# A four-layer graph network on eight cores: first transfers regrouped, aggregations by pairs of source chunks, and new instruction orders

### What is the reference?

```python
# layer 0: convolution along the nodes, messages by distance, GRU gates
h = relu(bn1(conv1(x.T)))                      # 1 tap
x_conv = relu(bn2(conv2(h)) + x.T).T           # 17 taps
s = x @ w_se.T + b_se                          # 3 columns
A = exp(-dist(s, s)) * adj
x_nmp = A @ relu(x @ w_msg.T + b_msg)
gi, gh = [x_conv, x_nmp] @ w_ih.T + b_ih, x @ w_hh.T + b_hh
r, z = sigmoid(gi_r + gh_r), sigmoid(gi_z + gh_z)
x = ln(x + (1 - z) * tanh(gi_n + r * gh_n) + z * x)
# layer 1: attention weights, normalized by degree on both sides
A = adj * sigmoid(leaky(x @ W_q) @ leaky(x @ W_k).T * 128**-0.5)
d = A.sum(-1) ** -0.5
x = ln(x + d[:, None] * A * d[None, :] @ leaky(x @ W_lin + b_lin))
# layer 2: hyperbolic aggregation
x = ln(x + project(expmap0(adj @ logmap0(x))))
# layer 3: graph convolution, A_hat = adj + identity, degree-normalized
x = ln(x + relu(A_norm @ (x @ W.T + b) * mask))
```

### Which lines change?

It does these things.

- Parameters and mask are stored in front of the message and first-convolution weights, and come in one transfer (`FIRST`), which is issued first. Of the factor weights only 44 columns are sent, and GpSimd sets the remaining 84 columns of their two parts to zero.
- X of graph 0 comes in two halves, X of both graphs is split in halves, and `messages` and `first_conv` work by halves. The odd weights come in two transfers, the sum weights are prepared in two parts.
- The second warm-up group has 2 matmuls in place of 6; of the later warm-ups, 16 in all as before, some stand elsewhere.
- Aggregations of layers 1 and 2 take two source chunks for both output chunks of a half, and then the other two; that of layer 3 is issued chunk by chunk, and so is `summed_messages`.
- The inverse root of the attention degrees is computed by halves, the gate biases in steps of their own.
- All engines have new orders.

```diff
-            load_x(0)
             load_first_weights()
+            load_first_x(0)
+            load_first_x(1)
             load_x(1)
-            load_parameters()
             load_biases()
-            load_odd_weights()
+            load_odd_weights(0)
+            load_odd_weights(1)
             load_even_weights()
...
-            def attention_power(g):
+            def attention_power(g, half):
+                at = of_half(half)
                 pool.wait_ge(ev["d_safe"], g + 1)
-                Q.tensor_tensor(D[g][:, 2, :], D[g][:, 1, :], POW[:, 1, :], ALU.pow).then_inc(ev["d_pow"], 1)
+                Q.tensor_tensor(D[g][:, 2, at], D[g][:, 1, at], POW[:, 1, 0:2], ALU.pow).then_inc(ev["d_pow"], 1)
...
-            def rest_of_x(g):
-                dve.wait_ge(ev["xh"], g + 1)
-                V.tensor_tensor(XL[g][:, :], X_IN[g][:, :], XH[g][:, :].bitcast(F32), ALU.subtract).then_inc(ev["xl"], 1)
+            def rest_of_x(g, half):
+                dve.wait_ge(ev["xh"], half_of(half, g))
+                V.tensor_tensor(two_cols(XL[g], half), two_cols(X_IN[g], half), two_cols(XH[g], half).bitcast(F32),
+                                ALU.subtract).then_inc(ev["xl"], 1)
...
-            def aggregate_nodes(half, out, adj, rows, done, wait_rows=None):
+            def chunk_rows(half, rows, out, adj, moving, done):
+
                 for c in range(2 * half, 2 * half + 2):
-                    for k in range(C):
-                        if wait_rows and c == 0:
-                            wait_rows(k)
-                        last = mm(out(c), adj[:, k, c * P:(c + 1) * P], rows[:, k, :], start=(k == 0), stop=(k == C - 1))
+                    for k in range(2 * rows, 2 * rows + 2):
+                        last = mm(out(c), adj[:, k, c * P:(c + 1) * P], moving[:, k, :], start=(k == 0 and c % 2 == 0),
+                                  stop=(k == C - 1 and c % 2 == 1))
+                if rows:
                     last.then_inc(done, 1)
...
+            def first_conv(g, half):
                 pe.wait_ge(rest_first, 1)
-                pe.wait_ge(ev["xl"], g + 1)
-                product(CONV[g], [(weight(S_CONV1), XT[g])]).then_inc(ev["conv1_done"], 1)
+                pe.wait_ge(ev["xl"], half_of(half, g))
+                last = product(two_cols(CONV[g], half), [(weight(S_CONV1), [two_cols(x, half) for x in XT[g]])],
+                               first=half == 0, last=half == 1)
+                if half:
+                    last.then_inc(ev["conv1_done"], 1)
...
             kept_warm(8)
-            kept_warm(6, K[1])
-            messages(0)
-            first_conv(0)
-            first_conv(1)
+            messages(0, 0)
+            kept_warm(2, K[1])
+            first_conv(0, 0)
+            messages(0, 1)
+            first_conv(0, 1)
+            messages(1, 0)
+            messages(1, 1)
             message_bias(0)
-            messages(1)
             message_bias(1)
+            first_conv(1, 0)
+            first_conv(1, 1)
             factors(0)
             factors(1)
...
-            summed_messages(0)
-            odd_taps(0, 6, EVEN)
-            new_of_state(0)
-            reset_of_state(0)
-            update_of_state(0)
-            reset_of_messages(0)
-            update_of_messages(0)
+            summed_messages(0, 3)
+            update_of_state(0)
+            odd_taps(1, 2, 4)
+            new_of_state(0)
+            update_of_messages(0)
+            reset_of_state(0)
+            update_of_conv(0)
+            reset_of_messages(0)
+            new_of_messages(0)
+            reset_of_conv(0)
+            summed_messages(1, 0)
+            summed_messages(1, 1)
+            new_of_conv(0)
+            summed_messages(1, 2)
+            summed_messages(1, 3)
             odd_taps(1, 4, 6)
-            reset_of_conv(0)
             odd_taps(1, 6, EVEN)
-            new_of_messages(0)
-            update_of_conv(0)
-            new_of_conv(0)
-            summed_messages(1)
             update_of_state(1)
...
-            last_aggregation(0, 0)
-            last_aggregation(0, 1)
+            last_aggregation(0, 0, 0)
+            last_aggregation(0, 1, 0)
+            last_aggregation(0, 1, 1)
+            last_aggregation(0, 0, 1)
+            last_aggregation(0, 0, 2)
+            last_aggregation(0, 0, 3)
+            last_aggregation(0, 1, 2)
+            last_aggregation(0, 1, 3)
             last_linear(0, 0)
             last_linear(0, 1)
-            last_aggregation(1, 0)
-            last_aggregation(1, 1)
+            last_aggregation(1, 0, 0)
+            last_aggregation(1, 0, 1)
+            last_aggregation(1, 0, 2)
+            last_aggregation(1, 0, 3)
+            last_aggregation(1, 1, 0)
             last_linear(1, 0)
+            last_aggregation(1, 1, 1)
+            last_aggregation(1, 1, 2)
+            last_aggregation(1, 1, 3)
             last_linear(1, 1)
```

More of the change, by code:

```diff
@@ L54 @@
 N_CONST = K_MASK + G * C
+SE_COLS = 44
+I_MSG = N_CONST
+I_CONV1 = I_MSG + P
+N_FIRST = I_CONV1 + P + SE_COLS
 ADDED = (4, 3)
@@ L181, in adj_resnorm_kernel @@
                              "s_less", "a0_side"))
-        even_diff, odd_diff = sem("even_diff"), sem("odd_diff")
+        even_diff, odd_diff, s_bg, s_se_pad, s_x_rest = (
+            sem(n) for n in ("even_diff", "odd_diff", "s_bg", "s_se_pad", "s_x_rest"))
         lead_first, lead_sum, lead_even, lead_odd, lead_gates = (
@@ L269, in load_identity, with load_odd_weights @@
                 sp.dma_start(IDENT, ident_d).then_inc(s_ident, 16)
-            def load_odd_weights():
-                sp.dma_start(odd, odd_d).then_inc(s_odd_w, 16)
+            def load_odd_weights(part):
+                at = slice(part * ODD // 2 * P, (part + 1) * ODD // 2 * P)
+                sp.dma_start(odd[:, at], odd_d[:, at]).then_inc((s_odd_w0, s_odd_w1)[part], 16)
             def load_even_weights():
@@ L457, in sigmoid_and_tanh_tables, with leading_x, leading_sum_weights @@
                 nc.scalar.preload_act_table_set("sigmoid_and_others")
[L459 to L465, removed]
+            def leading_x(g, half):
+                act.wait_ge(s_x_rest if half > g else x_loaded[g], 16)
+                A(two_cols(XH[g], half), two_cols(X_IN[g], half), ACT.Copy).then_inc(ev["xh"], 1)
+            def leading_sum_weights(part):
+                at = slice(part * ODD // 2 * P, (part + 1) * ODD // 2 * P)
+                act.wait_ge((s_odd_w0, s_odd_w1)[part], 16)
+                A(WH[:, S_SUM:S_EVEN][:, at], odd[:, at], ACT.Copy).then_inc(lead_sum, 1)
             def leading_even_weights():
@@ L569, in support_norms @@
             def support_norms(g, half):
-                act.wait_ge(ev["agg2_done"], nth(2 * half + 1, g))
+                act.wait_ge(ev["agg2_done"], half_of(half, g))
                 for c in (2 * half, 2 * half + 1):
@@ L588, in last_linear @@
                     A(RES[g][:, c, :], cols(last_bank(g, c), c), ACT.Relu, scale=DM[g][:, c:c + 1]).then_inc(ev["res_ready"], 1)
-            leading_x(0)
-            leading_x(1)
+            leading_x(0, 0)
+            leading_x(0, 1)
+            leading_x(1, 0)
+            leading_x(1, 1)
             first_conv(0)
-            leading_sum_weights()
+            leading_sum_weights(0)
             first_conv(1)
+            leading_sum_weights(1)
             squares(0)
             parts(0)
+            messages(0)
             leading_even_weights()
+            messages(1)
             squares(1)
-            leading_gate_weights()
             parts(1)
-            messages(0)
-            messages(1)
             exps(0, 0)
@@ L856, in scaled_attention @@
                 at = of_half(half)
-                dve.wait_ge(ev["dinv_ready"], g + 1)
+                dve.wait_ge(ev["dinv_ready"], half_of(half, g))
                 dve.wait_ge(ev["xact_ready"], g + 1)
@@ L862, in first_residual @@
             def first_residual(g, half):
-                dve.wait_ge(ev["agg1_done"], nth(2 * half + 1, g))
+                dve.wait_ge(ev["agg1_done"], half_of(half, g))
                 for c in range(2 * half, 2 * half + 2):
@@ L1148, in product @@
                         k += 1
-                        done = mm(out[:, :], wgt[i], mov[j], start=(first and k == 1), stop=(last and k == 3 * len(terms)))
+                        done = mm(out, wgt[i], mov[j], start=(first and k == 1), stop=(last and k == 3 * len(terms)))
                 return done
@@ L1182, in factors, with messages @@
             def factors(g):
                 pe.wait_ge(rest_first, 1)
-                pe.wait_ge(ev["xl"], g + 1)
+                pe.wait_ge(ev["xl"], half_of(1, g))
                 pe.wait_ge(s_se, 2)
-                pe.wait_ge(s_pad_set, 1)
-                product(FACTORS[g], [(weight(S_SE), XT[g])], last=False)
+                pe.wait_ge(s_se_pad, 1)
+                product(FACTORS[g][:, :], [(weight(S_SE), XT[g])], last=False)
```

(125 more changed lines are left out.)

233 lines of the change are left out of this document (127 added, 106 removed).

### Where does the old version spend its time?

How to read it: one execution, slowest core, us unless ns; L and a number is a source line. 1 busy time by engine, 2 the same in 40 slices (tenths; PEclk the granted TensorE clock), 3 DMA queues, 4 the chain that set the end, 5 groups by cost and what they waited for, 6 DMA issues and landing times.

```text
span 110.0 us, 1814 instructions; the slowest of 8 cores (109.2 to 110.0 us)
## 1 busy us (share of the span) xinstructions
PE 99.4 (90%) x568; PEld 78.6 (71%) x568; DVE 76.7 (70%) x293; ACT 55.0 (50%) x118; POOL 44.9 (41%) x74
## 2 busy tenths in 40 slices
PE   5999999999999999999999989999899878899700
PEld 4787589999984888558734657599699667789600
DVE  3431989999200426889679931689998999899881
ACT  4225999572900412950974656650412748458900
POOL 5043000400699100403602773377605968871450
PEclk9999999999999999999999999999999999999975
DMA  3898999100000000000000000000000000000113
GB/s 95 134 369 204 365 305 333 66 0 0 0 0 0 0 6 0 3 3 0 0 0 0 0 0 0 6 0 3 0 3 6 0 0 0 0 0 3 48 48 95
DMA packets 3597, 5.76 MB, mean 52 GB/s; under 512 B 386, under 2 KB 1668, under 8 KB 3588
## 3 DMA queue, kind: packets, MB, share of 16 engines
q1 hardware_dynamic: 3588, 5.65, 17.4%
HBM read 5.13 MB, written 0.52 MB: 51 GB/s over the span
## 4 chain that ended last, share of the span: by engine, by line
PE 69%; DVE 16%; POOL 6%; issue 3%; ACT 2%; POOLq 1%; DVEq 0%
PE PS_CONV L1155 12%; PE PS_D L1149 11%; PE PS_D L1246 6%; PE PS_K L1155 5%; PE PS_K L1174 3%; PE PS_D L1162 3%; PE PS_CONV L1341 3%; PE PS_K L1341 3%; PE PS_D L1174 3%; POOL SD L373 3%; PE PS_K L1149 3%; PE PS_K L1162 2%; DVE ST L733 2%; POOL T L392 2%; PE PS_D L1194 2%
## 5 line engine op out<-in xcount | busy, mean ns | idle before, releaser
L373 POOL TENSOR_TENSOR SD<-MV,POW 128x2 f32<-128x2 f32 x12 | 8.5, 710 | 15.5 <-DVE MV L743 15.5
L1155 PE MATMUL PS_CONV<-H1H,WH 128*128 128x256 f32 x36 | 10.5, 293 | 0.0
L1155 PE MATMUL PS_CONV<-H1H,WL 128*128 128x256 f32 x36 | 10.2, 282 | 0.0
L1155 PE MATMUL PS_CONV<-H1L,WH 128*128 128x256 f32 x36 | 10.1, 281 | 0.0
L1162 PE MATMUL PS_D<-ONER 128*128 128x512 f32 x24 | 8.5, 492 | 1.4 <-POOL ONER L315 1.4
L1246 PE MATMUL PS_D<-A,MSG 128*128 128x512 f32 x16 | 7.2, 592 | 0.0
L1155 PEld LDWEIGHTS PS_CONV<-H1H,WH 128*128 128x128 f32 x36 | 6.8, 189 | 0.4 <-issue 0.2
L1155 PEld LDWEIGHTS PS_CONV<-H1L,WH 128*128 128x128 f32 x36 | 6.8, 189 | 0.4 <-issue 0.2
L792 DVE TENSOR_TENSOR STR<-PS_D,STL 128x512 fp32r<-128x512 f32 x2 | 1.4, 692 | 8.2 <-ACT STL L505 8.2
L399 POOL TENSOR_TENSOR ADJ<-ADJ,IDENT 128x512 f32<-128x512 f32 x2 | 2.6, 1290 | 10.5 <-DMA IDENT<-in_ident 10.5
L349 POOL TENSOR_TENSOR X_IN<-LATE,X_IN 128x512 f32<-128x512 f32 x2 | 2.6, 1292 | 10.5 <-ACT LATE L523 10.5
(11 more groups left out here) (237 smaller groups left out, 309.2 us busy)
## 6 DMA issues: line engine op xcount, KB each, us to landing
ADJ<-in_adjT SPq DMA_DIRECT2D x2, 1024.0 KB, 12.5
LATE<-in_even SPq DMA_DIRECT2D x1, 576.0 KB, 7.5
LATE<-in_gates SPq DMA_DIRECT2D x1, 576.0 KB, 12.1
X_IN<-in_xT SPq DMA_DIRECT2D x2, 256.0 KB, 3.8
LATE<-in_odd SPq DMA_DIRECT2D x1, 512.0 KB, 5.4
out<-OUT SPq DMA_DIRECT2D x4, 128.0 KB, 1.8
WF<-in_plain SPq DMA_DIRECT2D x1, 256.0 KB, 13.1
LATE<-in_less SPq DMA_DIRECT2D x1, 256.0 KB, 13.0
```

The lines of the kernel that those rows point to most:

```text
L373: Q.tensor_tensor(SD[g][:, layer, 1, of_half(half)], MV[g][:, layer, 2, of_half(half)], POW[:, 1, 0:2], ALU.pow).then_inc(ev[f"ln{layer}_r ...
L1155: last = mm(out, w[:, at_col + k * P:at_col + (k + 1) * P], h[:, k:k + PH], start=(k == 0 and i == 0), stop=(k == count - 1 and i == 2))
```

### What were the times without the change?

| what | before |
|---|---|
| time, median of 3 | 112.17 us (111.98 to 112.26) |
| time of the profiled execution | 111.81 us |
| its span, slowest core | 110.0 us (cores: 109.2 to 110.0) |
| granted TensorE clock by core | 0.981 to 0.993 |
| TensorE busy | 99.4 us (90%), 568 matmuls |
| VectorE busy | 76.7 us (70%) |
| ScalarE busy | 55.0 us (50%) |
| GpSimd busy | 44.9 us (41%) |
| chain that ended last | TensorE 69%, VectorE 16%, GpSimd 6% |

### Faster or slower?

Run time went up by 1.5%.

The change makes the kernel slower: 113.75 us, median of 4 runs (113.58 to 114.19), against 112.08 us (4 runs, 111.90 to 112.26) in the same comparison. The ratio is 1.0152, with a 95% interval of 1.0129 to 1.0175.

A forecast was written before the change was run, and what follows sets the result against it. TensorE was taken to set the pace from the start through the gate stage, VectorE to limit from 72.75 us. The sum was 112.17 - 1.0 (start) + 0.2 (gate stage) - 0.5 (later stretch) = 110.9 us, range 109.6 to 112.2 us.

The forecast's parts named there:

- The start: Before the first convolution tap: four fewer warm-ups worth 1.57 us, minus 0.5 us for slower early matmuls, leaves 1.0 us gained.
- The supplies: At the start: transfers close but sufficient; batch-norm constants stop waiting, X of graph 1 due about 7.1 us, wanted about 8.4.
- The gate stage: Work only reordered there: nothing gained, perhaps 0.2 us lost while late odd taps of graph 1 delay its residual.
- The same VectorE instructions remain, so I count 0.5 us: From 72.75 us, where VectorE limits: unchanged VectorE instructions, so only 0.5 us counted as gain from pairs and interleaved aggregation.
- The pairs of source chunks and the interleaved last aggregation: From 72.75 us: TensorE begins on half the operands and less remains after the last chunk, 0.5 us gained.
- The way to the other side: TensorE stands at message bias, gate products needing the late residual, and attention, some 0.6 us each: 112.9 us; slower given 0.10.

### Why was the prediction wrong?

The forecast was 110.9 us (109.6 to 112.2 us, 0.77 for faster); measured were 113.75 us, against 112.08 us for the kernel before, a ratio of 1.0152 (1.0129 to 1.0175). The sum was short by 2.85 us.

**The cause is one line in GpSimd's new order.** The addition of the identity to graph 1's adjacency, 1.29 us on GpSimd, ran at 29.78 us in the old kernel and runs at 85.23 us in the new one, where VectorE computes, on 2 columns at a time, the factors of the operands that TensorE needs next. One of these VectorE instructions, which takes 0.16 us when the addition is elsewhere, took 1.28 us and ended with the addition. With this one line early again in GpSimd's order (at 43.03 us), and all the rest of the change kept, the kernel took 111.33 us (111.01 to 111.51) and was faster than before (ratio 0.9938, 0.9916 to 0.9960). With this line alone moved late in the old kernel, that kernel went from 112.02 to 113.90 us. Against the 112.02 us of the old kernel in that comparison, the rise of 1.73 us is thus made of -0.69 us for the rest of the change and +2.42 us for the addition.

The loss has two parts, the hold and the clock. They part cleanly when a core is timed from its first products behind the gate stage to the end of its span, which leaves out how early it got there:

| kernel, cores | us from there to the end |
|---|---|
| old kernel, 8 cores | 52.5 to 52.7 |
| new kernel with the addition early, 8 cores | 53.0 to 53.2 |
| new kernel with eight more warm-up matmuls in the wait, 8 cores | 54.1 to 54.3 |
| new kernel, the 4 cores that kept the clock | 54.2 |
| new kernel, the 4 cores that lost it | 55.2 to 55.4 |

The hold is 1.1 us of it: TensorE waited 2.10 us for its operands on every core, where the kernel with the addition early waited 1.00 us. The clock is another 1.1 us, on four of the eight cores: from 86 to 96 us their mean granted clock was 0.83 and that of the others 1.00. On one of them it was 0.50 in the 3.1 us behind the wait, which is the lower of the two levels (1.2 GHz), and 16 matmuls took 3.61 us; on the four they took 2.60 to 3.62 us, on the other cores 2.03 us. These four ended at 111.1 to 111.3 us, the others at 109.4 to 110.5 us, and the slowest core is the time. Which cores lose the clock changed from run to run, and I can't say what picks them: all eight had waited the same 2.1 us. The Trainium skill, "TensorE: Matmul & The Clock Gate", Part 1 (the HAM clock gate), has the clock at one of two levels by how busy TensorE has been lately; the trace agrees in that the clock fell only behind the longer wait (0.50 behind 2.10 us, 1.00 on every core behind 1.00 us). With the eight more warm-up matmuls the clock stayed at 1.00 on every core of the profiled execution, the slowest span fell by 0.9 us, to 110.4 us, and the time by only 0.41 us, to 113.34 us; why the time didn't follow the span stays open.

What kind of hold it is was seen by putting instructions of the same length, whose result nobody uses, in the late place. One that reads two tiles and adds them held the same VectorE instruction for 1.30 us (113.46 us for the kernel). One that only fills a tile let the VectorE instructions with two input tiles pass (0.16 and 0.15 us) and held a `tensor_scalar` on 2 columns for 1.11 us (112.99 us). So it isn't a late result in GpSimd's queue: nobody needs these two, and up to the operands VectorE waits for nothing that GpSimd does behind them. The Trainium skill, "SBUF — State Buffer", "Who interferes with whom", says that a VectorE instruction with two inputs in SBUF contends with a GpSimd instruction that reads SBUF, "not with one that only writes it", and that the 2-port modes, which `tensor_scalar` can enter, contend with GpSimd, the later of the two being blocked until the other is done; both runs agree with it. A third case doesn't fit "until the other is done": while a power on 128x4 elements in SBUF ran on GpSimd, for 1.01 us as the profile has it, VectorE's instructions with two inputs took 0.14 to 0.15 us.

Now step by step.

- **The start was to give 1.0 us** (four warm-ups less, 1.57 us, minus 0.5 us for matmuls at a slower rate). It gave that: the first tap came at 12.76 instead of 13.80 us on the mean of the eight cores, 1.04 us earlier. The supplies held, as was said: the biases were taken up at 6.49 us.
- **The gate stage was to lose 0.2 us.** It lost nothing: TensorE was busy 22.38 of 22.38 us in it, and the first products behind it came 1.14 us earlier than before (means of the eight cores).
- **"The same VectorE instructions remain, so I count 0.5 us" is the step that failed.** It took the instructions to keep their durations because they were nearly the same ones (293 and 298). The forecast had 0.5 us gained behind the gate stage; there the kernel lost 1.6 us on the cores that kept the clock and 2.7 us on those that lost it, 1.1 us of it by the held instruction. VectorE's busy time rose from 76.7 to 81.9 us, as GpSimd's work now stands beside other instructions of VectorE. The new order of GpSimd was in the diff, the addition's 1.28 us and the chain of small VectorE instructions were in the trace of before; I never laid the one beside the other.
- **The pairs of source chunks and the interleaved last aggregation were to give 0.5 us.** With the addition early, the part behind the gate stage took 53.0 to 53.2 us instead of 52.5 to 52.7 us: 0.5 us lost. On core 1, the slowest in both runs, the lead over the old kernel was 1.25 us behind the gate stage (56.20 against 57.45 us) and 1.38 us at the end of the layer-2 products (91.77 against 93.15 us). The first aggregation of the last layer, which needs VectorE's rows R, was only 0.67 us ahead (92.84 against 93.51 us), behind a wait of 1.07 us (before: 0.36 us, and 0.42 us for the next rows), and the last product ended 0.42 us ahead (103.46 against 103.88 us). So TensorE handed back in waiting for VectorE what it had gained, and 0.8 us was left at the end of the span (109.2 against 110.0 us). Which of the new orders costs this 0.5 us wasn't tested one by one.
- **The way to the other side** was three waits of some 0.6 us, at message bias, gate products and attention, for 112.9 us (by its own terms 112.17 - 1.0 + 1.8 = 113.0 us). TensorE lost nothing in the first two places. By the attention degrees of graph 1 the lead had fallen from 1.14 to 0.72 us (74.11 against 74.83 us, means of the eight cores), but with the addition early it was back at 1.38 us (core 1) at the end of the layer-2 products. The loss came behind all three. That the number comes within 0.9 us of the measured 113.75 us is chance.

### What carries over to other kernels?

When an instruction of GpSimd moves in the order, look up in the old trace which VectorE instructions run where it will land: a tiny one (0.15 us) can be held for the whole of GpSimd's instruction, and it costs the kernel when TensorE's next operands hang on it. Put long GpSimd work beside a stage in which VectorE has slack. On eight cores a wait that costs only some cores the clock, as the 2.1 us here, costs the kernel in nearly every launch, since the slowest core is the time. And compare like cores: the slowest core before and the slowest after differed by 1.41 us at the first tap, the means of the eight by 1.04 us.

### What did the runs show of the hardware that was not expected?

- The loss isn't in proportion to the VectorE instruction: one on 128x2 elements took 1.28 us beside an addition of 1.29 us, and 0.16 us without it. Not every GpSimd instruction holds it: beside a power on 128x4 elements, 1.01 us at 84.25 us, the VectorE instruction of the same kind at 84.98 us took 0.15 us.
- Longer VectorE instructions cost nothing where TensorE is full. The six masked weights on VectorE took 7.2 us in all in the new kernel (681 to 3040 ns each), against 3.9 us before (682 to 690 ns). In the timeline of the new kernel, core 6, two of them stretch beside GpSimd's work on the weights and the masks:

```profile
27.37 2.66 POOL L375 TENSOR_TENSOR WL<-LATE,WH 128x1152 fp32r<-128x1152 f32 x1 [21.46 <-ACT WH L493]
27.53 4.73 DVE L815 TENSOR_TENSOR A<-A,ADJ 128x512 f32<-128x512 f32 x2
29.98 3.43 POOL L357 TENSOR_TENSOR A<-A,ADJ 128x512 f32<-128x512 f32 x2
```

  This is 3.3 of the 5.2 us by which VectorE's busy time rose. The kernel with the addition early has it too (684 to 3042 ns), and the gate stage lost nothing in either. That it is the same kind of hold wasn't tested.
- In the profiled executions the clock fell on one to four of the eight cores after waits of 1.9 to 2.1 us, on one after waits of 1.50 and 0.73 us with 4 matmuls between them (the old kernel with the late addition), and on none behind a wait of 1.0 us. It cost such a core about 1.1 us of its span (0.9 to 1.2).
- The time of a launch stood 1.8 us above the slowest span in the kernel before (111.81 against 110.0 us) and 2.4 us above it in the new one (113.68 against 111.3 us). This gap is open.
